# Cross-attention kernel: where the bias key's row differences are formed and who makes its logits

### What does this kernel compute?

```python
qh = (q_in @ wq + bq).reshape(b, q_len, H, K)          # H = 16, K = 128
kh = (kv_in @ wk + bk).reshape(b, t, H, K)
vh = (kv_in @ wv + bv).reshape(b, t, H, K)
kh = jnp.concatenate([kh, jnp.broadcast_to(bias_k, (b, 1, H, K))], axis=1)
vh = jnp.concatenate([vh, jnp.broadcast_to(bias_v, (b, 1, H, K))], axis=1)
logits = jnp.einsum('bqhk,bthk->bhqt', qh, kh) / jnp.sqrt(K)
weights = jax.nn.softmax(logits, axis=-1)
x = res + jnp.einsum('bhqt,bthk->bqhk', weights, vh).reshape(b, q_len, H * K) @ wo + bo
```

### Which lines change?

The differences bias_k - bk of all 16 pairs are formed at once on 16 partitions, right after the start (the load of bk and bias_k is issued ahead of that of cT), and stored to a DRAM scratch. From there, each pair's difference is fetched repeated on 128 partitions beside its bq; the first three pairs' fetches are issued together, after the store has landed. VectorE makes the logits from the query rows itself, by one accumulating multiplication for each head; GpSimd's subtractions and products go. The bias logits of pairs 4 to 8 of a layer stand later in VectorE's order: after the softmax sums of the pair two before.

```diff
@@ -125,7 +125,9 @@
     w_dram = dram("weights", [BLOCKS, 2, P, HALF])
     first_dram = dram("first_weights", [2, P, PART])
     vec_dram = dram("vecs", [P, VECS])
-    pair_row_dram = dram("pair_rows", [LAYERS * PAIRS, 3 * PW])
+    pair_row_dram = dram("query_rows", [LAYERS * PAIRS, PW])
+    key_row_dram = dram("key_rows", [LAYERS * PAIRS, 2 * PW])
+    key_shift_dram = dram("key_shift_rows", [LAYERS * PAIRS, PW], "Internal")
     row_dram = dram("stage_bias_rows", [LAYERS + 1, D])
     up_bias_dram = dram("up_bias_row", [1, F])
     out_dram = dram("out", [QN, D], "ExternalOutput")
@@ -187,7 +189,8 @@
         xT_raw = sb("xT_raw", [P, DC * QN])
         x = sb("x", [QN, D])
         vecs, stage_bias = sb("vecs_sb", [P, VECS]), sb("stage_bias", [P, D])
-        pair_rows = sb("pair_rows_sb", [P, ROW_SLOTS, 3, PW])
+        pair_rows = sb("pair_rows_sb", [P, ROW_SLOTS, 2, PW])
+        key_rows, key_shift = sb("key_rows_sb", [LAYERS * PAIRS, 2 * PW]), sb("key_shift", [LAYERS * PAIRS, PW])
         q_rows, bias_products = sb("q_rows", [QN, PW]), sb("bias_products", [QN, PW])
         probs = cT_raw[:].rearrange("q (h t) -> q h t", h=2)
         xn = result = xT_raw
@@ -222,12 +225,12 @@
 
 
         d_xT, d_wq, d_x, d_c, d_vecs, d_rows, d_up_bias, d_out = (sem(f"d_{s}") for s in ("xT", "wq", "x", "c", "vecs", "rows", "up_bias", "out"))
-        d_cT = sem("d_cT")
+        d_cT, d_key_rows, d_key_shift = sem("d_cT"), sem("d_key_rows"), sem("d_key_shift")
         d_raw = [[sem(f"d_raw_{s}{i}") for i in range(RAW_SLOTS)] for s in ("kq", "vo")]
         d_pair_rows = [sem(f"d_pair_rows{i}") for i in range(ROW_SLOTS)]
 
-        consts_ready, c_in_lo, vo0_lo, vd_ready, bias_row_ready, products_ready, spread_ready, rstd_ready, pool_chain = (
-            sem(s) for s in ("consts_ready", "c_in_lo", "vo0_lo", "vd_ready", "bias_row_ready", "products_ready", "spread_ready", "rstd_ready", "pool_chain"))
+        consts_ready, c_in_lo, vo0_lo, vd_ready, key_shift_ready, spread_ready, rstd_ready, pool_chain = (
+            sem(s) for s in ("consts_ready", "c_in_lo", "vo0_lo", "vd_ready", "key_shift_ready", "spread_ready", "rstd_ready", "pool_chain"))
 
         w_hi, w_lo = [sem(f"w_{s}_hi") for s in ("kq", "vo")], [sem(f"w_{s}_lo") for s in ("kq", "vo")]
 
@@ -287,9 +290,11 @@
 
                 if n > ROW_SLOTS:
                     sp.wait_ge(q_rows_ready, n - ROW_SLOTS)
-                    sp.wait_ge(products_ready, n - ROW_SLOTS)
-                sp.dma_start(pair_rows[:, n % ROW_SLOTS].rearrange("p r w -> p (r w)"), pair_row_dram[n - 1].partition_broadcast(P)
-                             ).then_inc(d_pair_rows[n % ROW_SLOTS], 16)
+                    sp.wait_ge(lb_ready, n - ROW_SLOTS)
+                elif n == 1:
+                    sp.wait_ge(d_key_shift, 16)
+                sp.dma_start(pair_rows[:, n % ROW_SLOTS, 0], pair_row_dram[n - 1].partition_broadcast(P)).then_inc(d_pair_rows[n % ROW_SLOTS], 16)
+                sp.dma_start(pair_rows[:, n % ROW_SLOTS, 1], key_shift_dram[n - 1].partition_broadcast(P)).then_inc(d_pair_rows[n % ROW_SLOTS], 16)
 
             def load_stage_bias(k):
                 if k:
@@ -300,17 +305,19 @@
 
             sp.dma_start(raw_first(WQ), first_dram[WQ]).then_inc(d_wq, 16)
             sp.dma_start(raw_first(WK), first_dram[WK]).then_inc(d_raw[0][0], 16)
+            sp.dma_start(key_rows[:], key_row_dram).then_inc(d_key_rows, 16)
             sp.dma_start(cT_raw[:], cT_dram).then_inc(d_cT, 16)
             load_half(0, 1)
             load_half(1, 0)
             load_half(2, 0)
             load_half(3, 0)
+            sp.wait_ge(key_shift_ready, 1)
+            sp.dma_start(key_shift_dram, key_shift[:]).then_inc(d_key_shift, 16)
             sp.dma_start(x[:], x_dram).then_inc(d_x, 16)
             sp.dma_start(vecs[:], vec_dram).then_inc(d_vecs, 16)
-            load_rows(1)
             sp.dma_start(c_raw[:], c_dram).then_inc(d_c, 16)
             load_half(4, 0)
-            for n in range(2, 1 + ROW_SLOTS):
+            for n in range(1, 1 + ROW_SLOTS):
                 load_rows(n)
             load_half(5, 0)
             load_stage_bias(0)
@@ -326,7 +333,7 @@
                     load_stage_bias(layer_of(n)[0] + 1)
                 if n == UP_BLOCK - 3:
                     sp.wait_ge(q_rows_ready, UP_BLOCK - 1)
-                    sp.wait_ge(products_ready, UP_BLOCK - 1)
+                    sp.wait_ge(lb_ready, UP_BLOCK - 1)
                     sp.dma_start(up_bias, up_bias_dram).then_inc(d_up_bias, 16)
             sp.wait_ge(result_ready, 1)
             sp.dma_start(out_dram, result[:]).then_inc(d_out, 16)
@@ -363,31 +370,17 @@
                 nc.gpsimd.tensor_tensor(rstd[:], var[:], minus_half[:], ALU.pow).then_inc(rstd_ready, 1)
                 pool.wait_ge(xn_ready, k + 1)
 
-            def pair_row(n, r):
-                return pair_rows[:, n % ROW_SLOTS, r]
-
-            def bias_row(n):
-                pool.wait_ge(d_pair_rows[n % ROW_SLOTS], 16 * ((n - 1) // ROW_SLOTS + 1 if n % ROW_SLOTS else n // ROW_SLOTS))
-                nc.gpsimd.tensor_tensor(pair_row(n, 2), pair_row(n, 2), pair_row(n, 1), ALU.subtract).then_inc(bias_row_ready, 1)
-
-            def bias_products_of(n):
-
-                if n > 1:
-                    pool.wait_ge(lb_ready, n - 1)
-                pool.wait_ge(bias_row_ready, n)
-                pool.wait_ge(q_rows_ready, n)
-                nc.gpsimd.tensor_tensor(bias_products[:], q_rows[:], pair_row(n, 2), ALU.mult).then_inc(products_ready, 1)
-
             def spread_weights(n):
 
                 pool.wait_ge(wb_ready, n)
-                if n > 1:
-                    pool.wait_ge(bc_done, n - 1)
+                pool.wait_ge(bc_done, n - 1) if n > 1 else pool.wait_ge(c_in_lo, 1)
                 for h in range(2):
                     ins = nc.gpsimd.tensor_scalar(spread[:, h], ones[:], wb[:, n % 2, h:h + 1], 1.0, ALU.mult, ALU.mult)
                 ins.then_inc(spread_ready, 1)
 
 
+            pool.wait_ge(d_key_rows, 16)
+            nc.gpsimd.tensor_tensor(key_shift[:], key_rows[:, PW:2 * PW], key_rows[:, 0:PW], ALU.subtract).then_inc(key_shift_ready, 1)
             for n in range(1, 4):
                 split_lo(n, 0)
 
@@ -397,43 +390,28 @@
                 ins = nc.gpsimd.tensor_tensor(vd[:, l], vecs[:, at + BIAS_V:at + BIAS_V + HEADS], vecs[:, at + BV:at + BV + HEADS], ALU.subtract)
             ins.then_inc(vd_ready, 1)
             ln_rstd(0)
-            bias_row(1)
             split_lo(4, 0)
             for l in range(LAYERS):
                 n0 = first_pair(l)
                 if l == 0:
                     split_lo(n0 - 1 + AHEAD[0], 0)
-                    bias_products_of(n0)
                     pool.wait_ge(c_in_hi, 1)
                     nc.gpsimd.tensor_tensor(cS[:, LO].rearrange("p c d -> p (c d)"), c_raw[:], cS[:, HI].rearrange("p c d -> p (c d)").bitcast(F32),
                                             ALU.subtract).then_inc(c_in_lo, 1)
-                    for n in range(2, 1 + ROW_SLOTS):
-                        bias_row(n)
-                    bias_products_of(n0 + 1)
                     split_lo(1, 1)
                     split_lo(n0 - 1 + AHEAD[1], 1)
                 else:
                     split_lo(n0 - 1 + AHEAD[0], 0)
-                    for i in range(ROW_SLOTS):
-                        bias_row(n0 + i)
-                    bias_products_of(n0)
                     if KEY_PAIRS[l] > AHEAD[0]:
                         split_lo(n0 + AHEAD[0], 0)
                     split_lo(n0 - 1 + AHEAD[1], 1)
-                    bias_products_of(n0 + 1)
                 for a in range(PAIRS):
                     n = n0 + a
                     if (2 if KEY_PAIRS[l] > AHEAD[0] else 1) <= a and n - 1 + AHEAD[0] < BLOCKS:
                         split_lo(n - 1 + AHEAD[0], 0)
                     spread_weights(n)
-                    if a == 0:
-                        bias_products_of(n + 2)
-                    if a + 3 < PAIRS:
-                        bias_row(n + 3)
                     if a:
                         split_lo(n - 1 + AHEAD[1], 1)
-                    if a + 3 < PAIRS:
-                        bias_products_of(n + 3)
                 ln_rstd(l + 1)
                 if l + 1 == LAYERS:
                     split_lo(DOWN_BLOCK, 1)
@@ -684,17 +662,20 @@
 
             def query_rows(n):
 
-                dve.wait_ge(d_pair_rows[n % ROW_SLOTS], 16 * ((n - 1) // ROW_SLOTS + 1 if n % ROW_SLOTS else n // ROW_SLOTS))
+                dve.wait_ge(d_pair_rows[n % ROW_SLOTS], 32 * ((n - 1) // ROW_SLOTS + 1 if n % ROW_SLOTS else n // ROW_SLOTS))
                 if n > 1:
                     dve.wait_ge(qT_done, n - 1)
-                    dve.wait_ge(products_ready, n - 1)
                 dve.wait_ge(q_done, n + 1)
                 nc.vector.tensor_tensor(q_rows[:], q_ps, pair_rows[:, n % ROW_SLOTS, 0], ALU.add).then_inc(q_rows_ready, 1)
 
             def bias_logits(n):
 
```

(18 more changed lines are left out.)

### Where does the old version spend its time?

How to read it: one execution, slowest core, us unless ns; L and a number is a source line. 1 busy time by engine, 2 the same in 40 slices (tenths; PEclk the granted TensorE clock), 3 DMA queues, 4 the chain that set the end, 5 groups by cost and what they waited for, 6 DMA issues and landing times.

```text
span 226.1 us, 5514 instructions; the slowest of 8 cores (221.4 to 226.1 us)
## 1 busy us (share of the span) xinstructions
PE 213.3 (94%) x1399; PEld 188.6 (83%) x1399; DVE 169.1 (75%) x380; ACT 144.8 (64%) x305; POOL 144.2 (64%) x222
## 2 busy tenths in 40 slices
PE   6779999899799999999999899999999999989995
PEld 5668878699688999999898678998898999968784
DVE  1363567989999979687937779999999968775432
ACT  4355685677668767677836656588778765754430
POOL 1044589979968976665960894468998866074410
PEclk9958999999999999999999999999999999999889
DMA  5999893277594353546200058816423022000000
GB/s 98 288 277 278 176 327 108 111 155 277 153 208 149 111 171 104 186 136 178 91 7 0 0 109 215 280 77 174 159 111 96 3 95 68 29 0 0 3 0 23
DMA packets 9247, 28.44 MB, mean 126 GB/s; under 512 B 1153, under 2 KB 1921, under 8 KB 9218
## 3 DMA queue, kind: packets, MB, share of 16 engines
q1 hardware_dynamic: 9218, 28.10, 42.8%
HBM read 27.96 MB, written 0.13 MB: 124 GB/s over the span
## 4 chain that ended last, share of the span: by engine, by line
PE 80%; DVE 6%; issue 4%; DMA 3%; ACT 2%; POOL 1%; SPq 1%; DVEq 0%; ACTq 0%; POOLq 0%
PE cmix_ps L1085 18%; PE scores_ps L953 16%; PE g_ps L953 7%; PE x_ps L1096 7%; PE pT_ps L1058 7%; PE q_bank L953 6%; PE pT_ps L953 5%; DMA cT_raw<-cT 3%; PE cmix_ps L953 3%; PE q_bank L1164 2%; PE x_ps L953 2%; PE pT_ps L1066 1%; PE pT_ps L1286 1%; PE q_bank L979 1%; DVE cT_raw L738 1%
## 5 line engine op out<-in xcount | busy, mean ns | idle before, releaser
L357 POOL TENSOR_TENSOR w_kq_parts<-raw_kq,w_kq_parts 128x256 fp32r<-128x256 f32 x72 | 51.4, 745 | 28.1 <-ACT w_kq_parts L465 27.4
L357 POOL TENSOR_TENSOR w_vo_parts<-raw_vo,w_vo_parts 128x256 fp32r<-128x256 f32 x72 | 53.7, 776 | 18.1 <-ACT w_vo_parts L465 17.4
L1085 PE MATMUL cmix_ps<-probsT,c_parts 128*128 128x256 f32 x384 | 50.1, 285 | 0.3
L1085 PEld LDWEIGHTS cmix_ps<-probsT,c_parts 128*128 128x128 f32 x384 | 47.5, 191 | 1.0 <-issue 0.8
L493 ACT ACTIVATE cT_raw<-scores_ps,softmax_stats 128x512 f32<-128x512 f32 x33 | 22.7, 691 | 12.4 <-DVE softmax_stats L725 9.4
L508 ACT ACTIVATE probsT<-pT_ps 128x512 fp32r<-128x512 f32 (+1 forms) x34 | 18.4, 584 | 12.8 <-PE pT_ps L1058 12.7
L716 DVE TENSOR_REDUCE softmax_stats<-scores_ps 128x1 f32<-128x512 f32 x33 | 22.5, 683 | 3.3 <-PE scores_ps L953 2.9
L1058 PE MATMUL pT_ps<-ident,cT_raw 128*128 128x128 f32 x132 | 20.0, 280 | 2.8 <-DVE x L775 1.3
L747 DVE TENSOR_TENSOR probsT<-pT_ps,probsT 128x512 fp32r<-128x512 f32 (+1 forms) x34 | 21.4, 667 | 1.5 <-ACT probsT L508 0.9
L1058 PEld LDWEIGHTS pT_ps<-ident,cT_raw 128*128 128x128 f32 x132 | 15.1, 143 | 6.6 <-issue 5.8
L953 PE MATMUL scores_ps<-cT_parts,gS 128*128 128x512 f32 x66 | 17.4, 415 | 2.4 <-DVE cT_parts L819 2.4
(11 more groups left out here) (166 smaller groups left out, 428.7 us busy)
## 6 DMA issues: line engine op xcount, KB each, us to landing
raw_vo<-weights SPq DMA_DIRECT2D x19, 512.0 KB, 3.4
raw_kq<-weights SPq DMA_DIRECT2D x18, 512.0 KB, 5.6
pair_rows_sb<-pair_rows SPq DMA_DIRECT2D x16, 384.0 KB, 5.1
raw_kq<-first_weights SPq DMA_DIRECT2D x2, 256.0 KB, 4.2
cT_raw<-cT SPq DMA_DIRECT2D x1, 512.0 KB, 7.8
c_raw<-c_rows SPq DMA_DIRECT2D x1, 512.0 KB, 10.5
stage_bias<-stage_bias_rows SPq DMA_DIRECT2D x3, 128.0 KB, 6.7
xT_raw<-xT SPq DMA_DIRECT2D x1, 128.0 KB, 3.1
```

Source lines behind the costliest of these rows:

```text
L357: ins = nc.gpsimd.tensor_tensor(wS[half][:, s, LO, at], raw[half][:, n % RAW_SLOTS, at], wS[half][:, s, HI, at].bitcast(F32), ALU.subtract)
L1085: ins = nc.tensor.matmul(cmix_ps[:, j], cS[:, s, c, j * P:(j + 1) * P], probsT[:, part, c], start=(c == 0 and (part, s) == (HI, LO)), stop ...
```

### How long did it take before?

| what | value |
|---|---|
| median of 3 runs | 227.73 us (226.53 to 239.2) |
| the profiled execution | 227.65 us, its span 226.1 us |
| TensorE busy | 213.3 us, 94% |
| VectorE busy | 169.1 us, 75% |
| ScalarE busy | 144.8 us, 64% |
| GpSimd busy | 144.2 us, 64% |
| granted TensorE clock, cores 0 to 7 | 0.977 to 1.000 of full speed |
| chain that ended last | TensorE 80%, VectorE 6%, DMA 3% (the load of cT) |
| issue of the load of cT | at 2.43 us, 0.43 us |
| repeated row loads (pair_rows) | 16 of 384 KB, median 5.1 us to landing |

### What was predicted before the run?

The prediction took TensorE to set the pace, with VectorE nearly full. From 227.7 us it added 1.5 for VectorE and 0.4 for the issue, and took off 1.5: 228.1; it predicted 228.0 us, range 225.0 to 231.0.

### What happened to the run time?

Slower: a run takes 0.6% more time than it did.

The changed kernel took 227.69 us (median of 20 runs) beside 227.24 us for the kernel before; the ratio is 1.006, with a 95% interval of 1.0032 to 1.0087. It is slower by about 1.4 us. The ratio is taken over the fast runs alone, the medians over all runs, slow ones of some per cent more included, so a ratio here is not the quotient of its two medians. The profiled execution took 229.96 us, and its slowest core has a span of 228.4 us, against 227.65 and 226.1 us before.

A forecast was written before the change was run, and what follows sets the result against it.

The forecast's parts named there:

- TensorE sets the pace with VectorE close behind, and GpSimd never directly: At 45 to 60 and 145 to 160 us: TensorE busy 13.84 and 14.90 of 15 us, VectorE 14.36 and 14.77.
- Each accumulating instruction takes 0.28 us alone, and GpSimd delays a pair of them by 0.3 us: VectorE's bias logits: 0.56 us a pair against 0.41 for the reduction, plus 0.3 us of delay from GpSimd.
- forecast plus 7: VectorE's accumulating instructions in place of reductions: growth of 0.45 us a pair, 7 us in all, GpSimd's delay included.
- Less GpSimd work shortens VectorE's other instructions by 2.5 us: VectorE's other operations held up by GpSimd: shortened by perhaps 2.5 us in all.
- in place of 4.5: VectorE's remaining growth: 4.5 us of the 7, after other held-up operations shorten by perhaps 2.5 us.
- The added VectorE time costs 1.5 us: Crowded halves of the layers: of VectorE's remaining 4.5 us, perhaps 1.5 us reaches TensorE.
- GpSimd's relief gives 1.5 back: Earlier bias logits and weight halves, and fewer TensorE stalls like the one of 1.18 us: minus 1.5 us.
- long stalls of the kind that the prediction cited: Mix subtraction once took 2.46 us under four GpSimd subtractions, and TensorE then waited 1.18 us; fewer such stalls expected.
- An issue ahead of the context load costs 0.4 us: At the start: one more issue ahead of the context load, on whose arrival the chain of waits runs, costs 0.4 us.
- Weight halves come earlier: Weight halves come earlier with less GpSimd work; counted with earlier bias logits and fewer stalls as minus 1.5 us.

### Why was the prediction right, and where its terms were off?

Main cause of the outcome: the change is two changes that nearly cancel. Forming the differences once takes the subtractions off GpSimd and, alone, made the kernel faster: ratio 0.988 (0.981 to 0.995), about -2.8 us. Moving the products to VectorE, as accumulating instructions with both operands in SBUF, gave that back and 1.4 us more: 1.006 / 0.988 = 1.018, about +4.1 us (the two intervals leave some 0.8% on either side). They cost this much because GpSimd holds them up and because they stand ahead of what TensorE needs next. With one operand in PSUM (and the query bias's share of the logit left out) the 32 instructions took 0.28 us each and the kernel was at 0.986 of the time before (0.979 to 0.993); with both in SBUF, beside the same addition, they took 0.51 us on average and it was at 1.019 (1.006 to 1.033). The traces agree on the sizes: from VectorE's first subtraction for the mixed values (the mix subtraction) to its last, a core of the changed kernel took 150.2 us, with the differences alone formed once 145.7, and before 148.8 to 151.3.

- **TensorE sets the pace with VectorE close behind, and GpSimd never directly: held.** In the changed kernel TensorE waited 4.2 us for VectorE's output addition (`x`) and 1.6 us for its query rows on core 3, and had no wait of note for GpSimd.
- **Each accumulating instruction takes 0.28 us alone, and GpSimd delays a pair of them by 0.3 us: held, but for a missing term.** The fastest took 0.279 and the mean 0.445 us. The read of the accumulator, 0.08 us each, was missing. Together 15.7 us in place of 6.6: plus 9.1, forecast plus 7.
- **Less GpSimd work shortens VectorE's other instructions by 2.5 us: too small.** They lost 8.5 us, three groups alone 5.9 (17.3 to 15.4, 6.2 to 3.5, 12.2 to 10.9), and VectorE grew by 0.6 us in all in place of 4.5.
- **The added VectorE time costs 1.5 us, and GpSimd's relief gives 1.5 back: both mis-sized, in opposite directions.** Forming the differences once, run alone, gave -2.8 us, which leaves +4.1 for the rest of the change. The prediction reasoned from sums of VectorE's time; but VectorE's sum stayed the same and the time rose. What counted was the instruction that TensorE waits for next: the logits were put between the softmax sums and the output addition, where a pair of them, 0.95 us from its start to that of the addition, was followed by a wait of TensorE of 0.83 us, five times in all. The relief was larger than forecast, but not mainly by ending long stalls of the kind that the prediction cited (1.18 us of TensorE's time behind a mix subtraction of 2.46 us; it began under the second of four pieces of a weight split and was passed by the product behind them too). Such hold-ups, on six of eight cores before and on none after, added 0.9 us in layer 1's first pair and 0.4 to 1.7 us in layer 2; the two cores without any still came down from 148.8 to 145.7 us in the stretch above, with the differences formed once. Many small hold-ups of VectorE ended there: the median mix subtraction fell from 0.84 to 0.56 us, and VectorE's sum from 169.1 to 165.1 us.
- **An issue ahead of the context load costs 0.4 us: not separated.** The load was issued 0.48 us later (2.91 against 2.43), and no run changed that alone. The kernel with the differences formed once has the same start and is the faster one.
- **Weight halves come earlier: not so.** On two of eight cores of the changed kernel TensorE waited 4.06 and 1.00 us at the start of layer 1 behind a late weight half, before at most 0.15 us.
- **The place of the logits.** With the logits back in the reductions' old place the ratio was 1.0033 (1.0002 to 1.0064): TensorE's waits for the output addition fell from 4.2 to 1.5 us, but the instructions met GpSimd's split of the output weights and took 0.635 us on average. From the first to the last mix subtraction it was 147.9 us. So the place has a part, 2.3 us of that stretch, but alone it doesn't bring the time below the kernel before; an operand in PSUM, compared at one place, was worth 4.7 us of it (149.6 to 144.9).
- **Left open.** With GpSimd's long context subtraction started only after the first logits, the wait of 1.35 us at the head of layer 1 fell away (0.2 us left), yet the ratio was 1.0096 (1.0052 to 1.014). Only 0.3 to 0.7 us of it was left at the first mix subtraction, and the slowest core had a late weight half; the rest is not settled. Nor is the size of the subtractions' part: with additions in their place the ratio was 0.997 (0.992 to 1.002), and 1.3 to 2.9 us of the stretch came back. What delays the weight halves was not tested.

The forecast of 228.0 us, within 2%, met the measured 227.69; that is in part luck. Two errors of 1.3 and 2.6 us had opposite signs, and the forecast started from 227.7 us for the kernel before (three runs), where twenty runs gave 227.24: it added 0.4 us, and about 1.4 were measured.

The hold-up has a rule in the Trainium skill, page "SBUF — State Buffer", section "Who interferes with whom": a VectorE instruction with two SBUF inputs contends with a GpSimd instruction that reads SBUF, and one with at most one SBUF input, outside the two-port modes, doesn't. The traces agree: over the 32 cases beside GpSimd's work it was 0.28 to 1.67 us with two SBUF inputs and 0.276 to 0.294 us with one in PSUM, and 0.406 to 0.413 us for the 16 reductions. The same page, section "Summary: rules for kernel authors", says that the one that issues second is blocked until the first finishes. The accumulating instruction under the long subtraction was (1.67 us, to 0.16 us past its end), but a VectorE instruction can lose more than once, as the last section shows; there the measurement decides.

### What carries over to other kernels?

Before work moves from GpSimd to VectorE, look at where its operands lie: here an elementwise instruction with both in SBUF paid for GpSimd instructions that it met (0.41 to 0.64 us on average in place of 0.28), and one that read PSUM didn't. The kernel with the PSUM operand left the query bias's share out of the logits, though; no run put it back in another way. Read its price from the instruction that stands behind it in VectorE's order and from who waits for that, not from VectorE's busy sum. Where a change has two halves, time them apart: here the simpler half alone was worth 1.2%, and the other hid it. A wait taken away counts only if it is still gone further down: 1.35 us at the head of a layer became 0.7 us or less at its first pair.

### What did the runs show of the hardware?

A VectorE instruction can be passed over by several GpSimd instructions in a row. In the kernel before, core 3, the mix subtraction was issued at 157.29 us, in the middle of GpSimd's queue of four pieces and a product; it ended at 159.69, 0.28 us after the product (start, us, instruction):

```profile
155.88 2.84 POOL L357 TENSOR_TENSOR w_vo_parts<-raw_vo,w_vo_parts 128x256 fp32r<-128x256 f32 x4
...
157.29 2.40 DVE L770 TENSOR_TENSOR mixS<-c_raw,mixS 128x256 fp32r<-128x256 f32 x1 [0.22 <-ACT mixS L532]
158.69 0.72 POOL L379 TENSOR_TENSOR bias_products<-q_rows,pair_rows_sb 128x256 f32<-128x256 f32 x1
```

In the other pairs of that core, but for layer 1's first, it took 1.01 us or less. The output additions of core 3 around this hold-up follow one another by 10.79 us, and by 8.40 us in the next pair. The same two pairs on core 0, without it, took 9.08 and 8.38 us, so it was worth 1.7 us. In the changed kernel both take 9.25 us. Core 3, then core 0:

```profile
151.71 0.41 DVE L775 TENSOR_TENSOR x<-pT_ps,x 128x256 f32<-128x256 f32 x1
...
162.50 0.41 DVE L775 TENSOR_TENSOR x<-pT_ps,x 128x256 f32<-128x256 f32 x1
...
170.90 0.41 DVE L775 TENSOR_TENSOR x<-pT_ps,x 128x256 f32<-128x256 f32 x1
```

```profile
151.88 0.41 DVE L775 TENSOR_TENSOR x<-pT_ps,x 128x256 f32<-128x256 f32 x1
...
160.96 0.41 DVE L775 TENSOR_TENSOR x<-pT_ps,x 128x256 f32<-128x256 f32 x1
```

An accumulating instruction on 128 columns took 0.279 us with both operands in SBUF and no hold-up and 0.276 us with one in PSUM, so two SBUF operands cost next to nothing by themselves; reading each accumulator out took 0.08 us more.
